# Phase two of a two-part transformer kernel in pairs of tiles, with the residual kept by feature and keys turned before they are squared

**Trace summary.** How to read it: one execution, slowest core, us unless ns; L and a number is a source line. 1 busy time by engine, 2 the same in 40 slices (tenths; PEclk the granted TensorE clock), 3 DMA queues, 4 the chain that set the end, 5 groups by cost and what they waited for, 6 DMA issues and landing times. The chain is left out here.

```text
span 2054.2 us, 59707 instructions
## 1 busy us (share of the span) xinstructions
PE 1772.3 (86%) x20400; PEld 1443.1 (70%) x20400; DVE 1810.5 (88%) x4662; ACT 1603.6 (78%) x3240; POOL 1458.1 (71%) x1400
## 2 busy tenths in 40 slices
PE   6836899989999989999989999989999989999984
PEld 2325777777777777777777777777777767777773
DVE  6977999989999989999999999999999999998984
ACT  4015788888888888888888888888888888888882
POOL 3946777776777776777776777777777777777761
PEclk9967999999999999999999999999999999999996
DMA  5000110111110011110011111011111011110010
GB/s 161 0 1 19 32 30 23 31 61 31 41 29 25 27 61 31 41 31 28 23 61 31 41 31 28 23 61 33 38 31 28 23 61 38 34 31 28 23 30 21
DMA packets 43704, 72.94 MB, mean 36 GB/s; under 512 B 15044, under 2 KB 27730, under 8 KB 43410
## 3 DMA queue, kind: packets, MB, share of 16 engines
q1 hardware_dynamic: 43666, 72.48, 12.4%
HBM read 21.34 MB, written 1.05 MB: 11 GB/s over the span
## 5 line engine op out<-in xcount | busy, mean ns | idle before, releaser
L848 POOL TENSOR_TENSOR kq<-kq,inv 128x512 f32<-128x512 f32 x288 | 338.3, 1201 | 274.1 <-DVE inv L1318 274.1
L1106 ACT ACTIVATE pT<-PS 64x512 f32<-64x512 f32 x384 | 227.3, 592 | 116.2 <-PE PS L867 114.0
L862 PE MATMUL PS<-w_hi,x_hi 128*128 128x512 f32 x576 | 261.2, 454 | 33.0 <-DVE w_lo L1335 24.2
L806 POOL TENSOR_TENSOR kq<-kq,kq_sin 128x1024 f32<-128x1024 f32 x96 | 227.8, 2372 | 78.7 <-DVE kq_sin L1184 78.7
L1045 ACT ACTIVATE sqr<-PS 128x512 f32<-128x512 f32 x384 | 209.0, 599 | 85.8 <-DVE kq_sin L1184 57.8
L1181 DVE TENSOR_TENSOR kq<-PS,turn_tab 128x512 f32<-128x512 f32 x384 | 258.9, 674 | 3.7 <-PE PS L864 3.1
L811 POOL TENSOR_TENSOR sqr<-sqr 128x512 f32<-128x512 f32 x192 | 239.0, 1266 | 0.0
L938 PEld LDWEIGHTS PS<-kT,qbd 128*64 128x64 f32 x6144 | 194.9, 138 | 52.5 <-issue 52.5
L863 PE MATMUL PS<-w_lo,x_hi 128*128 128x512 f32 x576 | 231.3, 402 | 0.0
L864 PE MATMUL PS<-w_hi,x_lo 128*128 128x512 f32 x576 | 231.1, 401 | 0.0
L1058 ACT ACTIVATE qbd<-PS 64x512 f32<-64x512 f32 x384 | 226.4, 590 | 3.2 <-PE PS L867 0.8
(11 more groups left out here) (147 smaller groups left out, 4549.1 us busy)
## 6 DMA issues: line engine op xcount, KB each, us to landing
vs<-vn SPq DMA_DIRECT2D x96, 384.0 KB, 3.3
vs<-vn SPq DMA_DIRECT2D x94, 128.0 KB, 2.3
wkq<-in_Wqkv SPq DMA_DIRECT2D x12, 512.0 KB, 4.9
w_v<-in_Wqkv SPq DMA_DIRECT2D x6, 512.0 KB, 6.5
w_o<-in_Wo SPq DMA_DIRECT2D x6, 512.0 KB, 4.5
w<-in_W SPq DMA_DIRECT2D x6, 341.0 KB, 2.9
X<-in_x SPq DMA_DIRECT2D x2, 512.0 KB, 4.3
ropes<-in_rope SPq DMA_DIRECT2D x1, 1024.0 KB
```

The lines of the kernel that those rows point to most:

```text
L806: nc.gpsimd.tensor_tensor(k, k, kq_sin[:, 0], ALU.add).then_inc(k_sum, 1)
L848: nc.gpsimd.tensor_tensor(part, part, by.unsqueeze(2).to_broadcast([P, 8, DH]), ALU.mult).then_inc(hat, 1)
L862: nc.tensor.matmul(bank(b), hi, w_hi[:, columns], start=True, stop=False)
```

**Starting point.**

| | before |
|---|---|
| median of 3 runs | 2054.63 us (2054.05 to 2055.77) |
| the profiled execution, its own time | 2055.97 us |
| span of its profile | 2054.2 us |
| PE busy | 1772.3 us, 86% |
| DVE busy | 1810.5 us, 88% |
| ACT busy | 1603.6 us, 78% |
| POOL busy | 1458.1 us, 71% |
| mean granted TensorE clock | 0.968 of full speed |

**Task.**

```python
def attn_layer(x, Wqkv, qs, ksc, Wo):
    qkv = x @ Wqkv                      # 128 -> 3 * 1024
    q, k, v = ...                       # 16 heads of 64
    q = l2norm(q) * qs
    k = l2norm(k) * ksc
    q = q * cos * scale + rotate_half(q) * sin * scale
    k = k * cos / scale + rotate_half(k) * sin / scale
    out = local_attention(q, k, v)      # windows of 32, each sees itself and the one before
    return out @ Wo

def ffn_layer(x, g, bln, W1, b1, W2, b2):
    xn = layernorm(x) * g + bln
    a, gate = jnp.split(xn @ W1 + b1, 2, -1)        # 2 * 341
    return a * jax.nn.gelu(gate, approximate=False) @ W2 + b2

for i in range(6):
    x = attn_layer(shift_tokens(x), ...) + x        # the upper 64 features come from the token before
    x = ffn_layer(shift_tokens(x), ...) + x
```

**Change tried.** The residual is kept with features on partitions (XS, with one extra column so that a shift is an offset), and the output product and the second feed-forward product write their results by feature, for two tiles (a pair) at once; so the norms, the feed-forward and the inverse-root chain run once for a pair. The transposes and copies that shifted x are gone. DVE turns keys, and then queries, by two whole multiplies of 128x1024 each; ACT squares them from PSUM after that. The chain for the pair before runs in the first tile's step only, each link between two other DVE instructions, with its short operands in PSUM. POOL takes the multiply that DVE had for half of the queries; the key edge goes from DVE to ACT. The lags grow: the chain runs for tiles one pair back, POOL multiplies the tile two back (m), scores are for the tile three back (t), and the value product for four back (o). The rotary table is loaded for each position. Phase one writes x by feature, phase three turns it back.

The core of the diff (POOL's step, PE's order up to the value projection, DVE's links, additions and step; ACT's step, the loads and phases one and three are left out):

```diff
-        X = sb("X", [P, BATCH, POS, DIM])
+        XS = sb("XS", [P, BATCH, LENGTH + 1])
...
+    def back(self, n):
+        return Tile(self.pair - n, 0, (self.par - n) % 2)
...
+            def add_turned(a, n, done):
+                whole, sines = kq[a.par][a.seq][:, n], kq_sin[:, n]
+                nc.gpsimd.tensor_tensor(whole[:, :, 0:HALF], whole[:, :, 0:HALF], sines[:, :, HALF:DH], ALU.add)
+                nc.gpsimd.tensor_tensor(whole[:, :, HALF:DH], whole[:, :, HALF:DH], sines[:, :, 0:HALF],
+                                        ALU.add).then_inc(done, 1)
+            def halve_squares(n, done):
+                part = sqr[:, n * HEADS:(n + 1) * HEADS, :]
+                nc.gpsimd.tensor_tensor(part[:, :, 0:HALF], part[:, :, 0:HALF], part[:, :, HALF:DH],
+                                        ALU.add).then_inc(done, 1)
+            def normalise(m, j):
+                for n, hat in enumerate((k_hat, q_hat)):
+                    part = kq[m.par][m.seq][:, n, 8 * j:8 * j + 8]
+                    by = inv[m.par][:, m.seq, n, 8 * j:8 * j + 8]
+                    nc.gpsimd.tensor_tensor(part, part, by.unsqueeze(2).to_broadcast([P, 8, DH]),
+                                            ALU.mult).then_inc(hat, 1)
-            def step(now):
-                nxt, a, t, f = (now.lag(n) for n in (-1, 0, 1, 3))
+            def step(a):
+                nxt, m, t = a.lag(-1), a.lag(2), a.lag(3)
+                f, ahead, w = a.back(3), a.back(-1), a.back(2)
...
                 if a.live:
+                    pool.wait_ge(k_turned, a.index + 1)
+                    add_turned(a, 0, k_sum)
+                    pool.wait_ge(k_squared, a.index * 2 + 2)
+                    halve_squares(0, k_halved)
+                if a.seq == 0 and f.live:
                     inverse_deviation(f)
+                if m.live:
+                    pool.wait_ge(norm_ready, m.pair + 1)
+                    pool.wait_ge(k_sum, m.index + 1)
+                    pool.wait_ge(q_sum, m.index + 1)
+                    normalise(m, 0)
+                if a.live:
+                    pool.wait_ge(q_squared, a.index * 2 + 2)
+                    halve_squares(1, q_halved)
                 if t.live:
                     pool.wait_ge(sum_chain, t.index * 4 + 2)
                     nc.gpsimd.tensor_tensor(pn[:, 0:8, :], exponents(0),
                                             er[:, 0:8].unsqueeze(2).to_broadcast([P, 8, KEYS]),
                                             ALU.mult).then_inc(p_ready[0], 1)
+                if m.live:
+                    normalise(m, 1)
+                if nxt.live:
...
+                    wait(pool, v_done, (nxt.index - 3) * 2)
+                    whole = tokens((0, P), nxt.seq, nxt.pos)
+                    hi, lo = x_hi[nxt.par][nxt.seq], x_lo[nxt.par][nxt.seq]
+                    nc.gpsimd.tensor_tensor(hi[:, :], whole, one[:, :].to_broadcast([P, P]),
+                                            ALU.mult).then_inc(x_rounded, 1)
+                    pool.wait_ge(x_rounded, nxt.index + 1)
                 if a.live:
+                    pool.wait_ge(q_turned, a.index + 1)
+                    add_turned(a, 1, q_sum)
+                if nxt.live:
+                    nc.gpsimd.tensor_tensor(lo[:, :], whole, hi[:, :].bitcast(F32),
+                                            ALU.subtract).then_inc(x_split, 1)
+                if a.seq == 1 and ahead.live:
...
+                    nc.gpsimd.tensor_tensor(turn_tab[p][:, :, :, :], rope_in[p][:, :, :, :], sc,
+                                            ALU.mult).then_inc(tab_ready, 1)
...
+            def step(a):
+                v, t, o = a.lag(2), a.lag(3), a.lag(4)
+                w, f, g = a.back(2), a.back(3), a.back(3)
+                first_half, second_half = a.seq == 0, a.seq == 1
                 if a.live:
                     pe.wait_ge(x_split, a.index + 1)
+                    pe.wait_ge(w_split, a.layer * W_CHUNKS + 2)
+                    wait(pe, k_squared, a.index * 2)
+                    wait(pe, k_turned, a.index)
+                    wait(pe, v_out, (a.index - 2) * 2)
                     for j in range(2):
+                        project(a, j, j).then_inc(k_done, 1)
+                if o.live:
+                    pe.wait_ge(v_shifted[o.seq], (o.pair + 1) * 16)
+                    pe.wait_ge(q_squared, so_far(a) * 2)
+                    pe.wait_ge(q_turned, so_far(a))
+                    values(o, 0)
+                    values(o, 1)
...
+                if second_half and g.live:
+                    pe.wait_ge(gelu_done, g.pair + 1)
+                    columns = (slice(0, TWO), slice(TWO, 2 * TWO))
+                    hidden(1, NCH - 1, LAST_BANK, columns[0])
+                    hidden(0, NCH - 1, LAST_BANK, columns[1]).then_inc(last_done, 1)
+                if t.live:
+                    pe.wait_ge(k_hat, t.index * 2 + 1)
+                    turn_heads(t, 0, 0).then_inc(tk_done, 1)
+                    pe.wait_ge(q_hat, t.index * 2 + 1)
+                    turn_heads(t, 1, 0).then_inc(tq_done, 1)
+                def project_q(j):
+                    if o.live:
+                        pe.wait_ge(o_out, o.index * 2 + j + 1)
+                    if j == 0:
+                        wait(pe, q_squared, a.index * 2)
+                        wait(pe, q_turned, a.index)
+                        pe.wait_ge(w_split, a.layer * W_CHUNKS + 4)
+                    project(a, 2 + j, 2 + j).then_inc(q_done, 1)
+                if a.live:
+                    project_q(0)
+                if t.live:
+                    pe.wait_ge(k_hat, t.index * 2 + 2)
+                    pe.wait_ge(tk_out, t.index * 2 + 1)
+                    turn_heads(t, 0, 1).then_inc(tk_done, 1)
+                if a.live:
+                    project_q(1)
+                if t.live:
+                    pe.wait_ge(q_hat, t.index * 2 + 2)
+                    pe.wait_ge(tq_out, t.index * 2 + 1)
+                    turn_heads(t, 1, 1).then_inc(tq_done, 1)
+                    pe.wait_ge(tk_out, t.index * 2 + 2)
+                    scores(t, 0)
+                    pe.wait_ge(tq_out, t.index * 2 + 2)
+                    scores(t, 1)
+                if second_half and g.live:
                     pe.wait_ge(w2_in, (g.layer + 1) * 32)
+                    pe.wait_ge(u_ready, g.pair + 1)
+                    pe.wait_ge(u_last_ready, g.pair + 1)
                     for c, (c0, m) in enumerate(CHUNKS):
+                        last = nc.tensor.matmul(bank(Y2_BANK)[:, 0:TWO], w2[0:m, c, :], u[0:m, c, :],
                                                 start=(c == 0), stop=(c == NCH - 1))
                     last.then_inc(y2_done, 1)
+                if v.live:
+                    pe.wait_ge(w_split, (v.layer + 1) * W_CHUNKS)
+                    pe.wait_ge(k_squared, so_far(a.lag(-1)) * 2)
+                    pe.wait_ge(k_turned, so_far(a.lag(-1)))
                     for half in range(2):
+                        project(v, half, 4 + half).then_inc(v_done, 1)
+                if second_half and w.live:
...
+                if t.live:
+                    probabilities(t, 0)
+                if first_half and f.live:
...
+                if t.live:
+                    probabilities(t, 1)
...
+            def turn_keys(a, n, c, dst):
+                src = bank(2 * n, 2).rearrange("p (h e) -> p h e", e=DH)
+                return nc.vector.tensor_tensor(dst, src, wide(turn_tab[a.par][:, n, c, :]), ALU.mult)
+            def link(c, n):
+                if not c.live:
+                    return
+                if n > 0:
+                    dve.wait_ge(norm_chain, c.pair * (LINKS - 1) + n)
+                if n == 0:
+                    dve.wait_ge(ss_done, (c.pair + 1) * 2)
+                    ins = nc.vector.tensor_scalar(clamped, ss[:, :, :].rearrange("p b h -> p (b h)"), 1e-24, None,
+                                                  ALU.max)
+                elif n == 1:
+                    ins = nc.vector.tensor_scalar(seed.bitcast(I32), clamped.bitcast(I32), 1, None,
+                                                  ALU.logical_shift_right)
+                elif n == 2:
+                    ins = nc.vector.tensor_scalar(y.bitcast(I32), seed.bitcast(I32), -1.0, float(RSQRT_SEED),
+                                                  ALU.mult, ALU.add)
+                elif n % 3 == 0:
+                    ins = nc.vector.tensor_tensor(tmp, clamped, y, ALU.mult)
+                elif n % 3 == 1:
+                    ins = nc.vector.scalar_tensor_tensor(tmp, tmp, -0.5, y, ALU.mult, ALU.mult)
+                elif n < LINKS - 1:
+                    ins = nc.vector.scalar_tensor_tensor(y, tmp, 1.5, y, ALU.add, ALU.mult)
+                else:
+                    wait(dve, k_hat, (c.pair - 1) * 4)
+                    wait(dve, q_hat, (c.pair - 1) * 4)
```

(234 more changed lines are left out.)

915 lines of the change are left out of this document (375 added, 540 removed).

**After the run.** The edit cost 18.9% of the run time.

The changed kernel takes 2444.33 us (median of 4 runs, 2438.92 to 2446.35) against 2055.03 us (the three runs of the table and one more); the ratio is 1.189, with a 95% interval of 1.187 to 1.191. It is slower by 389 us, although it does less: on the page of the profile the busy time of DVE falls from 1810.5 to 1481.1 us, that of ACT from 1603.6 to 1385.5, and POOL's stays. PE's rises from 1772.3 to 1850.0, at a lower granted clock (0.892 on average, 0.968 before). No engine is busy for more than 76% of the span. What grew is waiting.

What follows compares the result with a forecast made beforehand. The prediction took a loop through POOL as the bound: tiles of 24.0 and 20.0 us, mean 22.0 against 18.84, lose 300 us over 96 tiles. With some off for overlap it said 2320 us, 2120 to 2440.

Steps and rivals of the forecast that it cites:

- The loop through POOL: In each step POOL's first work waits for a projection that its own last split releases; that alone is 17.8 us.
- The first tile of a pair: POOL's multiplies wait 13.7 us from the projection's start for the last chain link, then 10.3 us of POOL work: 24.0 us.
- The second tile: Second tile of a pair, without the wait for the last link: 20.0 us, with the table and waits for scores.
- the term: POOL's standstill in each step for a projection and two turns of 1024 elements, estimated at 1.4 + 2.4 us.
- The overlap: An unspecified amount taken off the 300 us loss over 96 tiles before predicting 2320 us.
- My own sum: Mean tile of 22.0 us against 18.84, so 96 tiles lose 300 us, before some was taken off for overlap.
- The way to the other side: Last link early enough to hide behind POOL's own work: about 17.8 us a tile, 1960 us; chance of faster 0.12.

**Why the prediction was right in kind and short in size.**

**The cause.** The change is slower by 389 us because POOL and DVE take their work in a fixed order that puts what other engines need behind what nobody waits for. POOL splits x for the next projection as the last thing of its step, and its first work needs that projection; its multiplies wait in the first tile of each pair for the last link of the inverse-root chain, which DVE had spread over its whole step. With the split moved to the front of POOL's step the kernel took 2328.16 us, with the chain moved to the front of DVE's step 2337.11, with both 2202.29, and with the probabilities moved ahead as well 2100.49: 344 of the 389 us come back with the same work in another order.

**The loop through POOL: right.** I had put the wait from the projection to the last link at 13.7 us and POOL's work behind it at 10.3; in a pair read from the trace at 1000 us they are 13.41 and 9.6 (POOL's multiply takes 1.043 us now, not 1.203). The first tile of a pair was forecast at 24.0 us and takes 23.2. Some of this is luck: PE and DVE share the 13.41 as 6.8 and 6.6, where I had 6.3 and 7.4, and PE's own tail behind the probabilities (the gate and up products, and the last transposes), a second limit that I had not named, ended with the split (1039.08 and 1039.04 us).

**The second tile: too short, the first step that failed.** I gave the second tile of a pair 20.0 us, with POOL standing still for a projection and two turns, 3.8 us; in the same pair it takes 21.7, and POOL stands still for 6.7 to 6.9. DVE turns the keys behind the gated product, which waits for ACT's gelu: DVE waits 8.64 us there. ACT starts on the gelu only when PE's tail has given it the last transposed probabilities, and that tail ran at the lower clock. That wait can be read off DVE's order in the changed kernel, and I had left it out of the term. Over 48 such pairs it is 82 us; the first tile, 0.8 us shorter than forecast, gives 38 of them back.

**The overlap: the second step that failed.** My own sum was 2054.63 plus about 300, some 2355 us, and I said 2320, "some off for overlap", without a row that showed any. The runs show none. POOL's probabilities run from 188.7 to 2006.0 us before and from 221.8 to 2394.1 after: 355 us more over the 47 pairs from the first ones to the last, 7.6 us a pair, where my two tiles had 6.3 before anything was taken off.

**Left at nothing: the fill, the third step.** The first projection starts as before (162.1 us, 161.1 before), but the first probabilities on POOL come at 221.77 us, not at 188.70. The larger lags put two more steps between them, and 33 us that my sum did not have; with all the moves of order 22 of them stay. 355 and 33 are 388 of the 389. Of the 124 us between my 2320 and the 2444.33 measured, the overlap is 35, the fill 33, and the longer pairs (355 us for my 303) nearly all the rest.

**The clock: not foreseen, and not priced by itself.** The granted clock is 0.892 of full speed on average (0.968 before). It fell to 0.52 behind PE's wait of 4.0 us for the probabilities, and the gate and up products took 3.62 us there. It goes with the waits: keeping PE at work in that wait with 28 idle transposes, which held those products at 1.89 us, made the kernel slower, 2510.57 us; PE then waited for the split, and the projections behind it ran at a clock of 0.50, inside the loop. That run moved the low stretch and did not remove it. The same 18608 products kept PE busy for 1850.0 us in the changed kernel and for 1719.4 with all the moves of order. So, as an estimate, up to some 130 of the 344 us are the clock that came back with the waits gone; no run parts the two.

**The way to the other side** that I named, the last link hidden behind POOL's own work (1960 us), is far off: POOL is done with its other work 3.83 us before the link.

**The order that names the change** (DVE turns first, ACT squares second) is not to blame for the keys: with the keys squared first the kernel took 2514.41 us. The queries were not tried.

**Still open:** the last 45 us. In the best order an ordinary pair takes 37.47 us, no more than before. The first probabilities start at 210.38 us, 22 us later than before. Most of the rest lies where a layer starts: by the starts of POOL's probabilities two pairs in a row take about 44.6 us each there, some 14 us over two ordinary ones, where the kernel before loses 6; shorter pairs elsewhere give some of it back. Why the layer starts cost more was not tried.

**Each engine in its own order.** POOL waited from 1025.64 to 1029.47 us for the last link, though the query squares that it was to halve next were ready at 1026.69. The Trainium skill, "Perfetto Trace Analysis", section "Tensor Engine Instruction (MATMUL, LD_WEIGHTS)", calls ACT, DVE and GpSimd strict first in, first out; the trace agrees.

**What to carry to other kernels.**

When work is moved between engines that are all near 80% busy, follow the order in which each engine will take it, and look for a loop: an engine whose last work of a step releases the engine that its own first work waits for. Its length is the sum of the whole chain, whatever the busy shares say, and what others wait for belongs at the front of a queue. Price such a loop in every tile of the period, with each wait that stands in the order of its engines, and take nothing off for overlap that no row shows; add the fill of a deeper pipeline.

**What the runs showed of the hardware.**

- The lower clock moves with the waits. PE's wait of 4.0 us was followed by a granted clock of 0.52 for the products behind it. With 28 transposes in that wait the granted clock was 1.00 through them and through the products behind (1.89 us for eight, not 3.62), and the low stretch came behind the next wait (2.59 us of waiting, then 0.50).
- POOL's multiply of keys or queries (128x512) by the inverse norm took 1.203 us on average before and 1.043 us after, with no change to itself. The mean before mixes two values: in the tile at 1016 us the three multiplies took 1.04, 1.49 and 1.04 us, and DVE's own multiply of two operands from SBUF (1.57 us, from 1016.21) ran beside the first and into the second; after, that DVE work is gone. The Trainium skill, "GPSIMD Engine Reference", section "Specifications", says that POOL shares its SBUF interfaces with VectorE and contends with DVE instructions that have two SBUF inputs; the trace agrees in kind, and no run here tried it alone.
